# Two projections of the first attention layer in one block of sixteen steps, and a bias made inside the attention core

## What was changed

`projection` becomes `projections`, which takes a list of stages and runs all their steps in one block. The first two projections are two stages of one block with 16 steps. The weights, the bias and the low rank factors of the second stage are loaded at the start of that block. The three low rank products stand behind steps 0, 1 and 2, each with a copy or addition on VectorE. The bias is split at the start of the block. Steps 8 to 15 take their input from `x` through a pre-norm that is begun four steps ahead, step 8's too, so the `Head` between the two projections is gone. For the third projection the bias is loaded, and split, inside the windowed core. The last projection (`l3o`) runs as one stage. The core of the diff:

```diff
+class Bias:
+
+
+    PARTS = 3
+
+    def __init__(self, chip, s, bias):
+        self.chip, self.nc, self.bias = chip, chip.nc, bias
+        self.raw, self.rest = s.sb("b_raw", [self.PARTS, D]), s.sb("b_rest", [self.PARTS, D])
+        self.cut, self.rows = s.sb("b_cut", [self.PARTS, self.PARTS, D], BF16), s.sb("b_rows", [P, D], BF16)
+        self.ones = s.sb("ones", [P, P], BF16)
+        self.loaded, self.cleared, self.ready = s.sem("bias_loaded"), s.sem("bias_cleared"), s.sem("bias_ready")
+
+    def load(self, sp):
+        sp.dma_start(self.raw[:], bass.AP(tensor=self.bias.tensor, offset=self.bias.offset, ap=[[0, self.PARTS], [1, D]]))\
+            .then_inc(self.loaded, 16)
+
+    def clear(self, g):
+        self.nc.gpsimd.memset(self.rows[:], 0.0)
+        self.nc.gpsimd.memset(self.ones[:], 1.0)
+        g.drain()
+        g.sem_inc(self.cleared, 1)
+
...
+    def split(self, v):
+
+        nc, cut, rows, ident = self.nc, self.cut, self.rows[0:self.PARTS, :], self.chip.ident[0:self.PARTS, :]
+        v.wait_ge(self.loaded, 16)
+        v.wait_ge(self.cleared, 1)
+        nc.vector.tensor_copy(cut[:, 0], self.raw[:])
...
+    def tensor(self, pe, i):
+
+        ld, la, lu, lx = self.tiles
+        wait(pe, self.taken, i)
+        if i == 0:
+            pe.wait_ge(self.loaded, 64)
+            last = self.nc.tensor.matmul(self.banks[0], ld[:], la[:], start=True, stop=True)
+        elif i == 1:
+            last = self.nc.tensor.matmul(self.banks[1], lu[:], self.m1[:], start=True, stop=True)
+        else:
+            for c in range(KC):
+                last = self.nc.tensor.matmul(self.banks[2][:, c, :], self.m2[:, c * P:(c + 1) * P], lx[:],
+                                             start=True, stop=True)
+        last.then_inc(self.made, 1)
+
+    def vector(self, v, i, w):
+
+        v.wait_ge(self.made, i + 1)
+        if i < 2:
+            last = self.nc.vector.tensor_copy((self.m1, self.m2)[i][:], self.banks[i])
+        else:
+            last = self.nc.vector.tensor_tensor(w[:], w[:], self.banks[2], ALU.add)
+        last.then_inc(self.taken, 1)
+
+
...
+    def load(self, sp):
+        sp.dma_start(self.w[:], self.weight.rearrange("(c p) n -> p c n", p=P)).then_inc(self.loaded, 16)
+        if self.bias and not self.prepared:
+            self.bias.load(sp)
+        if self.lora:
+            self.lora.load(sp)
+
+
+def projections(chip, name, stages, ahead=None, following=None):
+
 
 
...
+            for stage in stages:
+                stage.load(sp)
             if ahead:
...
             turn(0)
-            pe.wait_ge(loaded, 16 * loads)
-            if lora:
-
-                nc.tensor.matmul(chip.psum[0:rank, 4, 0:D], ld[:], la[:], start=True, stop=True)\
-                    .then_inc(small_done, 1)
-                pe.wait_ge(small_copied, 1)
-                nc.tensor.matmul(chip.psum[0:ud, 5, 0:D], lu[:], m1[:], start=True, stop=True)\
-                    .then_inc(small_done, 1)
-                pe.wait_ge(small_copied, 2)
-                for c in range(KC):
-                    last = nc.tensor.matmul(chip.psum[:, 6 + c, 0:D], m2[:, c * P:(c + 1) * P], lx[:],
-                                            start=True, stop=True)
-                last.then_inc(small_done, 1)
-                pe.wait_ge(weight_ready, 1)
-
-            for n in range(NB):
-                out = outs[n % OUTS]
+            for n in range(LAST):
+                out, stage = outs[n % OUTS], stages[n // NB]
                 wait(pe, xt_ready, n + 1)
                 wait(pe, post_ready, n - OUTS + 1)
+                if n % NB == 0:
+                    pe.wait_ge(stage.loaded, 16)
+                    if stage.bias:
+                        pe.wait_ge(stage.bias.ready, 1)
+                if low and 0 < n <= LOW:
+                    pe.wait_ge(low.taken, n)
                 for k in range(BT):
-                    if k == BT // 2 and n + 1 < NB:
+                    if k == BT // 2 and n + 1 < LAST:
                         turn(n + 1)
-                    if bias is not None and k % 2 == 0:
-                        if n == 0 and k == 0:
-                            pe.wait_ge(bias_ready, 1)
-                        nc.tensor.matmul(out[:, k:k + 2, :], ones[:], b_rows[:].unsqueeze(1).to_broadcast([P, 2, D]),
-                                         start=True, stop=False)
+                    if stage.bias and k % 2 == 0:
+                        nc.tensor.matmul(out[:, k:k + 2, :], stage.bias.ones[:],
+                                         stage.bias.rows[:].unsqueeze(1).to_broadcast([P, 2, D]), start=True, stop=False)
                     for c in range(KC):
-                        last = nc.tensor.matmul(out[:, k, :], xt[:, n % 2, c, k * P:(k + 1) * P], w[:, c, :],
-                                                start=(c == 0 and bias is None),
-                                                stop=(c == KC - 1 and (bias is None or k % 2 == 1)))
+                        last = nc.tensor.matmul(out[:, k, :], xt[:, n % 2, c, k * P:(k + 1) * P], stage.w[:, c, :],
+                                                start=(c == 0 and not stage.bias),
+                                                stop=(c == KC - 1 and (not stage.bias or k % 2 == 1)))
                 last.then_inc(projected, 1)
+                if low and n < LOW:
+                    wait(pe, post_ready, n - OUTS + 2)
+                    low.tensor(pe, n)
 
...
             def pre_statistics(n):
-                wait(v, rows_ready, n - 2)
-                pre[n % 2].statistics(v, lambda k: chip.x[:, n * BT + k, :])
+                m = n - NB
+                wait(v, rows_ready, m - 1)
+                v.wait_ge(added, m - m % 2 + 2)
+                pre[m % 2].statistics(v, lambda k: chip.x[:, m * BT + k, :])
 
             def pre_shift(n):
-                pre[n % 2].vector(v, (n - 1) // 2)
-
-            def cut_bias():
...
-
-            if own_norm:
-                pre_statistics(1)
-                pre_statistics(2)
-                pre_shift(1)
-            if lora:
-                for i, (t, bank) in enumerate(((m1, 4), (m2, 5))):
-                    v.wait_ge(small_done, i + 1)
-                    nc.vector.tensor_copy(t[:], chip.psum[0:t.shape[0], bank, 0:D]).then_inc(small_copied, 1)
-            if bias is not None:
-                v.wait_ge(loaded, 16 * loads)
-                cut_bias()
-            if lora:
-                v.wait_ge(small_done, 3)
-                nc.vector.tensor_tensor(w[:], w[:], chip.psum[:, 6:8, 0:D], ALU.add).then_inc(weight_ready, 1)
-            if own_norm:
-                pre_shift(2)
-                pre_statistics(3)
-            for n in range(NB):
+                pre[n % 2].vector(v, (n - NB) // 2)
+
+            for stage in stages:
+                if stage.bias and not stage.prepared:
+                    stage.bias.split(v)
+            for n in range(LAST):
+                if low and n < LOW:
+                    if n == LOW - 1:
+                        v.wait_ge(second.loaded, 16)
+                    low.vector(v, n, second.w)
                 wait(v, post_ready, n - 1)
                 v.wait_ge(projected, n + 1)
                 post[n % 2].statistics(v, lambda k: outs[n % OUTS][:, k, :])
-                if own_norm and n + 3 < NB:
+                if own(n + 3):
                     pre_shift(n + 3)
-                if own_norm and n + 4 < NB:
+                if own(n + 4):
                     pre_statistics(n + 4)
-                if following and n == NB - 2:
+                if following and n == LAST - 2:
                     following.apply(v)
                 post[n % 2].vector(v, n // 2)
-                if following and n == NB - 4:
-                    v.wait_ge(added, 2)
+                if following and n == LAST - 4:
+                    v.wait_ge(added, LAST - NB + 2)
                     following.statistics(v)
-            x = block_rows(NB - 1)
-            v.wait_ge(post_ready, NB)
-            nc.vector.tensor_tensor(x, x, post_rows[(NB - 1) % 2][:], ALU.add)
+            x = block_rows(LAST - 1)
+            v.wait_ge(post_ready, LAST)
+            nc.vector.tensor_tensor(x, x, post_rows[(LAST - 1) % 2][:], ALU.add)
 
...
-def windowed_core(chip, name, stacks, y, window):
+def windowed_core(chip, name, stacks, y, window, ahead):
 
     nc = chip.nc
     GROUPS, PER = stacks.groups, stacks.per
@@ -2267,6 +2316,8 @@
                 if n == 5:
                     stacks.store_keys(sp, NB - 1)
                     stacks.store_values(sp, NB - 1)
+                if n == CHUNKS - 4:
+                    ahead.load(sp)
 
         @block.tensor
         def _(pe):
@@ -2369,6 +2420,8 @@
                         turn(2 * n - 1)
                     if j == 3 and 0 <= n < CHUNKS:
                         turn(2 * n)
+                    if j == 2 and n == CHUNKS - 2:
+                        ahead.split(v)
 
         @block.gpsimd
         def _(g):
```

(114 more changed lines are left out.)

27 lines of the change are left out of this document (1 added, 26 removed).

## What the kernel has to compute

```python
# layer 0: output projection of the attention, then the feed-forward part
def _L0_attn_ref(...):
    ...
    return y @ w_o.T
def _L0_ffn_ref(hidden_states, W, b, lora_down, lora_up, down_aux, up_aux):
    lilora_weight = up_aux @ (lora_up @ (lora_down @ down_aux))
    base = jnp.einsum('bsi,oi->bso', hidden_states, W) + b
    delta = jnp.einsum('bsi,oi->bso', hidden_states, lilora_weight)
    return base + ALPHA * delta
# layer 1: windowed attention with an output projection and its bias
def _L1_attn_ref(...):
    ...
    return out @ Wo + bo
...
x = x + _layernorm(_L0_attn_ref(_layernorm(x, axis=-1), ...), axis=-1)
x = x + _layernorm(_L0_ffn_ref(_layernorm(x, axis=-1), ...), axis=-1)
x = x + _layernorm(_L1_attn_ref(_layernorm(x, axis=-1), ...), axis=-1)
```

## Baseline

| | us |
|---|---|
| median of 3 executions (4465.38 to 4478.55) | 4467.24 |
| the profiled execution | 4461.61 |
| its span | 4459.5 |
| PE busy in the span | 3974.1 (89%) |
| DVE busy | 3387.1 (76%) |
| ACT busy | 2842.8 (64%) |
| POOL busy | 2061.6 (46%) |
| `l0o` products, first and last start | 844.8 to 881.4 |
| `l0f` products, first and last start | 902.2 to 943.0 |
| `l1o` products, first and last start | 1218.9 to 1257.7 |
| the eight transposes at the start of `l0f` | 1.94 |

### One profiled run, no edit

One profiled execution on the slowest core, in us unless ns is written; L12 is line 12 of the kernel. 1 busy time (PEld: TensorE's weight loads), 2 busy tenths in 40 slices (PEclk: granted clock), 3 DMA queues, 4 the chain that ended last, 5 costly groups with the idle time before them and its releaser, 6 DMA issues. The chain is left out here.

```text
span 4459.5 us, 103263 instructions
## 1 busy us (share of the span) xinstructions
PE 3974.1 (89%) x39268; PEld 2151.5 (48%) x39268; DVE 3387.1 (76%) x5859; ACT 2842.8 (64%) x4508; POOL 2061.6 (46%) x1888
## 2 busy tenths in 40 slices
PE   8899999877869942499999999999998999999888
PEld 4344444554638620245445454454454555555555
DVE  8899999565654469888888888887226888888586
ACT  3577777654444235688887888876124777777664
POOL 5122222331234549888888888878000222222322
PEclk9899999989978975699999999999998999999999
DMA  4211111014323434365555655555323222222000
GB/s 144 60 37 37 38 36 40 12 35 115 75 99 105 124 106 105 97 173 143 147 156 141 179 147 144 157 143 159 94 66 127 60 68 61 61 69 60 29 10 29
DMA packets 263623, 411.12 MB, mean 92 GB/s; under 512 B 52636, under 2 KB 139708, under 8 KB 263076
## 3 DMA queue, kind: packets, MB, share of 16 engines
q1 hardware_dynamic: 233480, 376.07, 30.6%
q0 software_dynamic: 6912, 18.88, 1.7%
q10 hardware_dynamic: 22848, 11.02, 1.0%
HBM read 351.85 MB, written 53.24 MB: 91 GB/s over the span
## 5 line engine op out<-in xcount | busy, mean ns | idle before, releaser
L1016 DVE CUSTOM_DVE_ANT_0 banks<-banks,l3s_table 128x1024 f32<-128x1024 f32 x512 | 620.1, 1240 | 100.7 <-PE banks L936 91.0
L1099 ACT ACTIVATE l3s_probs<-banks 128x512 f32<-128x512 f32 x1024 | 542.2, 595 | 230.2 <-PE banks L936 115.8
L2744 POOL TENSOR_TENSOR l_dbx<-l_u,l_bc 128x1024 f32<-128x1024 f32 x256 | 602.3, 2353 | 179.5 <-DVE l_u L3186 65.0
L1011 DVE TENSOR_REDUCE l0s_peak<-banks 128x1 f32<-128x1024 f32 x512 | 605.2, 1213 | 65.5 <-PE banks L936 64.7
L1099 ACT ACTIVATE l0s_probs<-banks 128x512 f32<-128x512 f32 x1024 | 536.1, 601 | 172.2 <-PE banks L936 170.4
L2754 POOL TENSOR_TENSOR l_ys<-l_ys,l_hc 128x1024 f32<-128x1024 f32 x232 | 547.8, 2361 | 41.8 <-DVE l_hc L3206 37.4
L3000 ACT ACTIVATE banks<-l_dt,l_decay 128x512 f32<-128x512 f32 x512 | 345.4, 686 | 218.4 <-DVE banks L3195 215.2
L2897 PE MATMUL banks<-l_ha,l_ring 128*128 128x512 f32 x1024 | 446.7, 593 | 0.1
L2897 PE MATMUL banks<-l_hb,l_ring 128*128 128x512 f32 x1024 | 442.9, 593 | 1.5 <-DMA l_ring<-in_l2f_stream 1.4
L3195 DVE TENSOR_TENSOR_SCAN banks<-banks,l_carry,l_dbx 128x512 f32<-128x512 f32 x256 | 329.5, 1289 | 76.1 <-ACT banks L3000 49.5
L3195 DVE TENSOR_TENSOR_SCAN banks<-banks,l_dbx 128x512 f32<-128x512 f32 x256 | 314.1, 1228 | 67.3 <-ACT banks L3000 39.3
(11 more groups left out here) (513 smaller groups left out, 7241.8 us busy)
## 6 DMA issues: line engine op xcount, KB each, us to landing
l_bc<-l_bc_rows SPq DMA_DIRECT2D x256, 512.0 KB, 5.3
l_ring<-in_l2f_stream SPq DMA_DIRECT2D x176, 512.0 KB, 6.5
l3s_table<-bias_table SPq DMA_DIRECT2D x16, 960.0 KB
qk_parts<-l0s_probs SPq DMA_DIRECT2D x96, 128.0 KB, 2.4
qk_parts<-l3s_probs SPq DMA_DIRECT2D x32, 384.0 KB, 3.4
y_rows<-l1f_out_b SPq DMA_DIRECT2D x80, 128.0 KB, 1.7
l0s_q_st<-qk_parts SPq DMA_DIRECT2D x64, 96.0 KB
l0s_k_st<-qk_parts SPq DMA_DIRECT2D x64, 96.0 KB
```

What stands on the lines that cost most here:

```text
L1011: nc.vector.tensor_reduce(out=peak[:, b % 2, t:t + 1], in_=s1[t % 2], axis=AX, op=ALU.max, negate=True).then_inc(s1_used, 1)
L1016: nc.vector.tensor_tensor_reduce(out=s1[t % 2], in0=s1[t % 2], in1=rows, scale=1.0, scalar=LOW, op0=ALU.add, op1=ALU.max, accum_out=peak[: ...
L1099: nc.scalar.activation(columns(probs[b % 2][:, t, :], half * 512, (half + 1) * 512), scores, ACT.Exp, scale=scale).then_inc(s2_used, 1)
L2744: nc.gpsimd.tensor_tensor(dbx[:, at:at + 2], u[:, 2 * mh:2 * mh + 2], bc[:, load % BR, 0].unsqueeze(1).to_broadcast([P, 2, TB]), ALU.mult)\
```

## On the chip

Change in run time: -0.29%.

| | us |
|---|---|
| before, median of 8 (4463.23 to 4478.55) | 4467.69 |
| after, median of 8 (4450.20 to 4465.79) | 4456.45 |
| profiled execution after, its span | 4450.84, 4449.0 |

The ratio of after to before is 0.9971, with a 95% interval of 0.9961 to 0.9982. The change makes the kernel 8 to 17 us faster; the medians differ by 11.2 us.

A forecast was written before the change was run, and what follows sets the result against it. TensorE was taken to set the pace inside the projections, the hand-over between blocks at the seams. Net 14.8 us at the joined seam plus 2.0 in the third projection gave 16.8, from 4467.24 to 4450.5 us, range 4443 to 4459.

The forecast's parts named there:

- the case to which I had given 0.27: Whole kernel: the time after the change stays within 0.3% of the time before, chance 0.27.
- The gap of 20.0 us: Seam between the first two projections, last product at 881.79 to first bias product at 901.82: goes off the path.
- The transposes that move into the step before: Step 7: the second projection's eight first transposes go in there, at an estimated 1.1 us.
- 1.4 forecast, without a row behind it: Step 8: starts with a busy TensorE instead of a cold one, worth perhaps 1.4 us.
- The low rank products cost 4.1 us between steps 0 to 2: First projection: low rank products interrupt these steps, 4.1 us on a warm TensorE, all on the path.
- Seven loads at once: Start of the joined block: seven loads issued together may delay the first weight by 0.4 us.
- The pre-norm of the second projection costs about 1 us: Steps 6 and 7, shorter than those it fitted into before: the pre-norm loads ScalarE, about 1 us.
- a window of 34 us in which TensorE was busy 32.04: Inside the second projection before the change: taken to show TensorE setting the pace, with ScalarE busy 27.81 us.
- The burst of small operations in the core takes back 0.7 us: Windowed core's last chunks: the bias's burst on VectorE delays the core's transposes, perhaps 0.7 us of 2.7 lost.
- The third projection's start: Turned rows to bias product: 2.7 us fall away with the bias made in the core; gain 2.0 us.
- The way in which it could have ended slower: Joined block: VectorE releases banks late, sixteen steps stretch by 1.5 us each, 24 us lost, about 4475; slower had 0.03.

The follow-up runs named there:

- the joined block alone: The changed kernel with the third projection's bias loaded and split at that projection's own start again: 4461.55 us against 4468.77 before the change, ratio 0.9988.

## Afterwards

### Why the prediction's range held, and which step of it missed

The main cause of the gain is that the drain between the first two projections is gone because they share a block. Their stretch, from the first transpose of the first projection to that of the next layer, fell from 111.2 us to 102.2; with the joined block alone it was 101.0, and with the low rank products, the bias and the loads made ahead but two blocks kept it was 108.2. These two runs were about equally fast in their first two steps, and some 1.2 us faster there than the kernels before and after; at equal starts 7.2 of the 9.0 us come from joining and 1.8 from making things ahead. The rest is the third projection, where a bias made inside the core saves 2.9 us at the start (5.72 to 2.83 us from its first transpose to its first bias product). About 2.0 us go back in the last projection. The medians fell from 4467.69 to 4456.45, by 11.2 us; forecast were 16.8, to 4450.5, with a range of 4443 to 4459. The stretches add up to about 10 us, which the interval of 8 to 17 us does not tell from 11.2. The gain is under 0.3%, the case to which I had given 0.27, against 0.70 for more. The range held because it was wide enough for one step that missed by 5.7 us, not because every step was right.

- The gap of 20.0 us between the last product of the first projection and the first bias product of the second goes off the path: right. 1.2 us of it are left. The transposes that move into the step before take 1.09 us (1.1 forecast). The second projection's first step had taken 6.57 us, at a granted clock of 0.72, a mixture of the two levels 1.2 and 2.4 GHz, behind a stretch with 0.61; the next, at 1.00, took 4.76. So 1.8 us were to be had there (1.4 forecast, without a row behind it). The changed kernel took 5.95 us for that step; the run with epsilon added on GpSimd took 4.80.
- The low rank products cost 4.1 us between steps 0 to 2: right in kind, a little too small. They cost 5.0 (1.37, 1.40 and 2.23), since TensorE waits 0.60, 0.60 and 0.94 us for VectorE's copy or addition each time. Seven loads at once, 0.4 us forecast: the start of the block took 0.2 us longer than before, but with the same loads it was 0.7 us shorter in the run with the joined block alone, so that this cost is not told from nothing.
- The pre-norm of the second projection costs about 1 us, in steps 6 and 7, as load on ScalarE, and nothing behind them: this is the step that failed. It cost 6.7 us: 1.9 in steps 6 and 7 (from the second half of step 6 to step 8 it took 8.33 us for 5.35, of which 1.09 are the transposes), and 4.8 in the second projection, where six steps of 5.95 us stand against two before, so four more (5.95 for 4.76). I had taken the second projection's pace from a window of 34 us in which TensorE was busy 32.04, and read it as a steady state. It was the start of one: that projection's steps took 6.57, three times 4.76, and then 5.91 and 5.96 us, once GpSimd's additions to x had begun (at 916.77, in its third step). In the joined block the additions of the first projection's steps are already under way, and all steps from 8 to 13 take 5.95. What sets them is a ring: GpSimd's addition to x of 2.36 us, an operation of VectorE on 128x4 elements that stands until it ends and takes 1.13 us for 0.17, the shift and the statistics of the post-norm, GpSimd's power (the reciprocal deviation), and the next addition. With the additions halved the steps took 5.05 us and the block 94.5; with that one operation's work done by GpSimd they took 4.8 and the block 92.8, the kernel 4441.41 us (ratio 0.9942 to the kernel before, 0.9924 to 0.9960).
- The reason given for the 1 us, ScalarE's load in steps 6 and 7, was wrong too. With the same load on ScalarE (busy 61.35 us in the block for 61.34), but epsilon added on GpSimd, these steps took 6.06 us in place of 8.33 and TensorE waited for nothing: the cost there was the same operation of VectorE.
- The burst of small operations in the core takes back 0.7 us: wrong, it costs nothing (9.51 us from the last maxima to the next block before, 9.52 after). The third projection's start therefore gains 2.9 us at the point itself, where 2.0 were forecast.
- Not seen at all: the four operations that normalise the first rows ahead of the last block take 3.40 us for 1.38 in the changed kernel, because GpSimd's addition gets between them. With the last projection made by the old function again they still took 3.40 us; why VectorE starts them 0.22 us late is open.
- The way in which it could have ended slower, VectorE stretching each of sixteen steps by 1.5 us, has happened in part: steps 8 to 13 were stretched, by 1.2 us, six of them and not sixteen. It was not by a late release of banks, as I had put it: TensorE waits for ScalarE's copy there, 0.96 to 1.18 us a step, and this behind VectorE.

### What to carry to other kernels

A mean over a short pipelined loop isn't its steady pace: look at the last steps before the drain, and ask whether the loop, made twice as long, would run at the pace of its start or of its end. When two blocks are joined, the gap between them is a good estimate of the gain only if the steps behind it keep their pace: here 20.0 us of gap went, and six steps behind it took 5.95 us where three had taken 4.76. Small operations deserve a look where VectorE and GpSimd both work on SBUF: here one of 128x4 elements, done eight times in the block, gave 9.4 us when it was moved to the other engine.

### What the runs showed of the hardware

A VectorE operation of 128x4 elements from SBUF to SBUF (tensor_scalar) stands while GpSimd adds in SBUF: 1.13 us for 0.17, at the end of each pre-norm's statistics in the joined block (1.61 the first time). Operations of 128x1 elements don't: four of them took 0.54 us in the middle of an addition, in the run with epsilon added on GpSimd, and 0.57 us elsewhere. Statistics (128x256 to 128x6) don't stand either: four from x took 1.39 us inside an addition (926.64 in the changed kernel, the addition from 926.08 to 928.44) and 1.40 us elsewhere. The Trainium skill, page "SBUF — State Buffer", section "Who interferes with whom", says that VectorE and GpSimd share one pair of ports, that it is locked for a whole instruction by whoever issues first, and that tensor_scalar can take it, in a mode of two ports. The Trainium skill, page "VectorE: DVE Perf Modes", section "What auto-detection actually checks", asks for that mode that source and destination be in SBUF with outermost non-unit dimensions both even or equal. The trace agrees for the operation of four elements, which meets this and stood 1.13 us; the four of one element, which have no such dimension, took 0.54 us beside an addition. That the ports are the reason was not tested by itself.

The same holds in the other direction, and the order is decided by tenths of a microsecond. Ahead of the last block four VectorE operations (128x256, SBUF to SBUF) normalise the first rows. Where they start at once, GpSimd's power beside them takes 1.25 us for 1.02 and its addition comes behind them; where VectorE is 0.22 us late, the addition gets in between and the fourth operation takes 2.43 us for 0.41. A change elsewhere in the program moved a block that it did not touch from one case to the other.
